# Slots of one tile in the LN1/V/first Q/K front, earlier request of the first expert's weights, and another order of the indirect DMAs in an attention + MoE layer

### Which function is being tuned?

```python
h = _layernorm(x) * (1 + ca) + sa
x = x + ga * attention(h, ...)      # inner layernorm, Q/K/V, causal softmax, W_o
h = _layernorm(x) * (1 + cb) + sb
x = x + gb * ffn(h, ...)

# attention: 16 heads of 64
xn = (xf - mu) * rsqrt(var + 1e-05) * ln_gamma + ln_beta
qkv = einsum('btd,ed->bte', xn, W_qkv)
scores = einsum('bqhd,bkhd->bhqk', Q, K) * scale      # causal mask, softmax
ctx = einsum('bhqk,bkhd->bqhd', A, V)
return einsum('btd,ed->bte', ctx, W_o)

# ffn: 8 experts, top 2 of each token
top_vals, top_idx = top_k(xf @ Wg, 2)
comb = one_hot(top_idx) x softmax(top_vals) * alpha
hdn = _layernorm(xf, ln_w[e], ln_b[e])
a = gelu(hdn @ fc1_w[e] + fc1_b[e])                   # 1024 -> 4096
y = a @ fc2_w[e] + fc2_b[e]                           # 4096 -> 1024
out = out + y * comb[:, e:e + 1]
```

### What does the change do?

LN1, V and the first Q/K, which went by groups of four tiles on every engine, go by slots of one tile (`FRONT` = 32 slots), with 8 buffers of `hn` where there were 4 and 6 of `xr` where there were 8. The loads of V's weights and the first Q/K weights stand behind GpSimd's memsets and no longer ahead of them. The preloads of A1 to A4 are issued at the step `pre`, behind the last product of scores and V, and the one of C1 at l2 step 17. In the expert loop gathers and biases are issued between weight loads, table and rows of unit s + 2 in slot s, and no longer at the head of the slot.

```diff
--- before.py
+++ after.py
-        hn = [at("hn%d" % i, (128, D), BF16, (120 + 2 * i) * kb) for i in range(4)]
+        hn = [at("hn%d" % i, (128, D), BF16, (120 + 2 * i if i < 4 else 144 + 2 * i) * kb) for i in range(8)]
         wst = [at("wst%d" % i, (128, ND * D), BF16, (40 + 16 * i) * kb) for i in range(2)]
         wst2 = at("wst2", (128, ND * D), BF16, 144 * kb)
-        xr = [at("xr%d" % i, (128, D), F32, (128 + 4 * i) * kb) for i in range(8)]
+        xr = [at("xr%d" % i, (128, D), F32, (128 + 4 * i) * kb) for i in range(6)]
...
-            for it in range(6):
-                g = it - 2
-                if 0 <= g < 4:
-                    e.wait_ge(*a_hx.at((g, 2)))
-                    e.wait_ge(*v_hx.at((g, 3)))
-                    if g == 0:
-                        e.wait_ge(*s_wv.at("all"))
-                        e.wait_ge(*a_mod.at(SA))
-                    for t in range(4 * g, 4 * g + 4):
-                        if t >= 2:
-                            e.wait_ge(*a_v.at(t - 2))
-                        for dc in range(ND):
-                            for half in range(2):
-                                ins = mm(SREG[t % 2][:, half * 512:half * 512 + 512],
-                                         hc(dc)[:, t * 128:(t + 1) * 128],
-                                         wv_sb[:, dc * D + half * 512:dc * D + half * 512 + 512],
-                                         dc == 0, dc == ND - 1)
-                        ins.then_inc(*t_v.up(t))
-                    qkv(0, 0, g, 2 * g)
-                    qkv(0, 1, g, 2 * g + 1)
-                g = it - 1
-                if 0 <= g < 4:
-                    e.wait_ge(*a_hn.at(4 * g + 3))
-                    for d2 in range(4):
+            for s in range(FRONT):
+                g, r = divmod(s - 8, 4)
+                if 0 <= g < 4 and r < 2:
+                    if r == 0:
...
+                t = s - 10
+                if 0 <= t < NQT:
+                    g = t // 4
+                    if t % 4 == 0:
+                        e.wait_ge(*a_hx.at((g, 2)))
+                        e.wait_ge(*v_hx.at((g, 3)))
+                    if t == 0:
+                        e.wait_ge(*s_wv.at("all"))
+                        e.wait_ge(*a_mod.at(SA))
+                    if t >= 2:
+                        e.wait_ge(*a_v.at(t - 2))
+                    for dc in range(ND):
+                        for half in range(2):
+                            ins = mm(SREG[t % 2][:, half * 512:half * 512 + 512],
+                                     hc(dc)[:, t * 128:(t + 1) * 128],
+                                     wv_sb[:, dc * D + half * 512:dc * D + half * 512 + 512],
+                                     dc == 0, dc == ND - 1)
+                    ins.then_inc(*t_v.up(t))
+                g, r = divmod(s - 12, 4)
+                if 0 <= g < 4 and r < 2:
+                    qkv(0, r, g, 2 * g + r)
...
+            def stats(t):
+                e.wait_ge(*s_xr[t % 6].at(t))
+                for half in range(2):
+                    e.bn_stats(bstx[t][:, 6 * half:6 * half + 6],
+                               xr[t % 6][:, 512 * half:512 * half + 512]).then_inc(*v_st.up())
+
+            def aggr(t):
+                e.bn_aggr(mvx[:, 2 * t:2 * t + 2], bstx[t][:]).then_inc(*v_st.up(("x", t)))
+
+            for s in range(FRONT):
+                g, r = divmod(s - 8, 4)
+                if 0 <= g < 4 and r < 2:
+                    d2 = 2 * r + 1
+                    if g == 0:
+                        e.wait_ge(*s_gb.at("all"))
+                    e.wait_ge(*t_tr.at((g, d2)))
+                    bank = OB[1].bitcast(BF16)
+                    for k in range(2):
+                        dc = 2 * d2 + k
+                        e.tensor_scalar(hc(dc)[:, g * 512:(g + 1) * 512],
+                                        bank[:, k * 512:k * 512 + 512],
+                                        gam_sb[:, dc:dc + 1], bet_sb[:, dc:dc + 1],
+                                        ALU.mult, ALU.add).then_inc(*v_hx.up((g, d2)))
+                if s < NQT:
+                    stats(s)
+                    done = v_st.now()
+                j = s - 2
+                if 0 <= j < NQT:
+                    if j == 0:
+                        e.wait_ge(*a_mod.at(CA))
+                        e.wait_ge(*a_mod.at(SA))
+                    if j >= 2:
+                        e.wait_ge(*v_h.at(("1", j - 2)))
+                    e.scalar_tensor_tensor(tf[j % 2][:], xr[j % 6][:], mvx[:, 2 * j:2 * j + 1],
+                                           ca_r[:], ALU.subtract, ALU.mult).then_inc(*v_t1.up(j))
+                if s < NQT:
+                    e.wait_ge(*done)
+                    aggr(s)
+                if 0 <= j < NQT:
+                    e.wait_ge(*v_t1.at(j))
+                    e.wait_ge(*a_rs.at(("1", j // 2)))
+                    if j >= 4:
+                        e.wait_ge(*a_hn.at(j - 4))
+                    e.scalar_tensor_tensor(h1[j % 4][:], tf[j % 2][:], rs1[:, j:j + 1], sa_r[:],
+                                           ALU.mult, ALU.add,
+                                           accum_out=s1[:, j:j + 1]).then_inc(*v_h.up(("1", j)))
...
+            for s in range(FRONT):
+                if s % 2 == 1 and s < NQT:
+                    e.wait_ge(*v_st.at(("x", s)))
+                    if s > 1:
+                        e.wait_ge(*a_rs.now())
+                    rsq(rs1[:, s - 1:s + 1], mvx[:, 2 * s - 1:2 * s + 2:2], ("1", s // 2))
+                if s == 1:
                     e.wait_ge(*t_md.at(CA))
                     e.activation(ca_r[:], SREG[0], AFT.Identity, bias=one_col[:]).then_inc(
                         *a_mod.up(CA))
                     e.wait_ge(*t_md.at(SA))
                     e.copy(sa_r[:], SREG[1]).then_inc(*a_mod.up(SA))
+                g, r = divmod(s - 8, 4)
+                if 0 <= g < 4 and r < 2:
+                    d2 = 2 * r
+                    e.wait_ge(*t_tr.at((g, d2)))
                     if g == 0:
+                        e.wait_ge(*s_gb.at("all"))
+                    bank = OB[0].bitcast(BF16)
+                    for k in range(2):
+                        dc = 2 * d2 + k
+                        e.activation(hc(dc)[:, g * 512:(g + 1) * 512],
+                                     bank[:, k * 512:k * 512 + 512], AFT.Identity,
+                                     bias=bet_sb[:, dc:dc + 1],
+                                     scale=gam_sb[:, dc:dc + 1]).then_inc(*a_hx.up((g, d2)))
+                t = s - 11
+                if 0 <= t < NQT:
+                    e.wait_ge(*t_v.at(t))
+                    va = vaug(t).rearrange("p (a c b) -> p a c b", c=3, b=64)
+                    ra = SREG[t % 2].rearrange("p (a c b) -> p a c b", c=2, b=64)
+                    e.copy(va[:, :, 0::2, :], ra).then_inc(*a_v.up(t))
+                t = s - 2
+                if 0 <= t < NQT:
+                    e.wait_ge(*v_h.at(("1", t)))
+                    if a_sq.n:
+                        e.wait_ge(*a_sq.now())
+                    e.activation(junk1[:], h1[t % 4][:], AFT.Square,
+                                 accum_out=s2[:, t:t + 1]).then_inc(*a_sq.up(("1", t)))
+                t = s - 4
+                if 0 <= t < NQT:
+                    if t % 2 == 0:
+                        e.wait_ge(*g_sm.at(("v", t // 2)))
+                        e.wait_ge(*a_rs.now())
+                        rsq(rs2[:, t:t + 2], e2[:, t:t + 2], ("2", t // 2))
+                        e.wait_ge(*g_sm.at(("n", t // 2)))
+                    if t >= 8:
+                        e.wait_ge(*t_tr.at(((t - 8) // 4, 3)))
+                    e.activation(hn[t % 8][:], h1[t % 4][:], AFT.Identity,
+                                 bias=nmr[:, t:t + 1], scale=rs2[:, t:t + 1]).then_inc(*a_hn.up(t))
+                g, r = divmod(s - 13, 4)
+                if 0 <= g < 4 and r < 2:
+                    if g == 0 and r == 0:
                         e.wait_ge(*g_zero.at("all"))
+                    qkv_out(0, r, g, 2 * g + r)
...
-            e.dma_start(wv_sb[:], wvT).then_inc(*s_wv.up("all", 16))
-            for i in range(4):
-                e.dma_start(wqk[i][:], wqkT[i // 2, i % 2]).then_inc(*s_wqk[i].up(i, 16))
-            for dst, src in ((tri[:], triF), (wg_sb[:], wgT), (iota_l[:], cst[:, 256:384])):
-                e.dma_start(dst, src).then_inc(*s_const.up("more", 16))
             e.wait_ge(*g_one.at("consts"))
             for kb_ in (*qq, *kk):
                 e.memset(kb_[64:128, :], 0.0).then_inc(*g_zero.up())
             e.wait_ge(*g_zero.now())
             for kb_ in kk:
                 e.memset(kb_[64:65, :], 1.0).then_inc(*g_zero.up("all"))
+            e.dma_start(wv_sb[:], wvT).then_inc(*s_wv.up("all", 16))
+            for i in range(4):
+                e.dma_start(wqk[i][:], wqkT[i // 2, i % 2]).then_inc(*s_wqk[i].up(i, 16))
+            for dst, src in ((tri[:], triF), (wg_sb[:], wgT), (iota_l[:], cst[:, 256:384])):
```

(94 more changed lines are left out.)

3 lines of the change are left out of this document (removed).

### Where does the old version spend its time?

One profiled execution on the slowest core, in us unless ns is written; L12 is line 12 of the kernel. 1 busy time (PEld: TensorE's weight loads), 2 busy tenths in 40 slices (PEclk: granted clock), 3 DMA queues, 4 the chain that ended last, 5 costly groups with the idle time before them and its releaser, 6 DMA issues.

```text
span 2422.9 us, 46088 instructions; the slowest of 8 cores (2329.5 to 2422.9 us)
## 1 busy us (share of the span) xinstructions
PE 1933.8 (80%) x16856; PEld 1189.9 (49%) x16856; DVE 816.7 (34%) x1604; ACT 906.5 (37%) x2027; POOL 747.4 (31%) x811
## 2 busy tenths in 40 slices
PE   2367898999999654512899999999998999999996
PEld 0122344444444322212776666666666666666663
DVE  1632777777777642430111111111111111111111
ACT  1443466767677434400433222222222222222220
POOL 5000131111111100111344444444444444444444
PEclk8687899999999877755999999999999999999998
DMA  9304112200000221298449978789989978766222
GB/s 180 86 0 70 25 21 45 45 1 10 10 10 11 86 83 70 87 169 145 77 81 154 161 137 151 128 165 151 164 149 159 165 133 153 118 99 110 29 23 35
DMA packets 92313, 223.93 MB, mean 92 GB/s; under 512 B 56336, under 2 KB 57088, under 8 KB 82880
## 3 DMA queue, kind: packets, MB, share of 16 engines
q0 software_dynamic: 71808, 191.39, 47.0%
q1 hardware_dynamic: 20288, 29.59, 3.9%
HBM read 1420.45 MB, written 33.03 MB: 600 GB/s over the span
## 4 chain that ended last, share of the span: by engine, by line
PE 70%; issue 9%; DVE 8%; DMA 5%; ACT 4%; another core or an unknown queue 2%; POOL 1%; DVEq 0%; ACTq 0%; SPq 0%; POOLq 0%
PE psS L480 36%; PE psP L480 18%; PE psO L480 15%; DMA wsl<-wt_A,idx_ws 3%; DVE pm L834 3%; DMA xg<-xn_d,idx_g 1%; DMA xr<-x_tok 1%; DVE bst L878 1%; DVE t L887 1%; PE psS L712 1%; ACT pt L1141 1%; ACT hn L1110 1%; DVE h L795 1%; ACT hT L1185 1%
## 5 line engine op out<-in xcount | busy, mean ns | idle before, releaser
L480 PE MATMUL psS<-xgT,wsl 128*128 128x128 bf16 x9984 | 613.0, 221 | 127.6 <-issue 77.2
L1218 ACT ACTIVATE a_A<-psS,stab 128x128 bf16<-128x128 f32 x1248 | 353.6, 371 | 906.4 <-PE psS L480 616.6
L480 PEld LDWEIGHTS psS<-xgT,wsl 128*128 128x128 bf16 x9984 | 581.5, 99 | 180.5 <-issue 147.5
L834 DVE TENSOR_REDUCE pm<-psP 128x1 f32<-128x512 f32 (+3 forms) x640 | 378.3, 608 | 166.1 <-PE psP L480 158.1
L1141 ACT ACTIVATE pt<-psS 128x1024 bf16<-128x1024 f32 (+1 forms) x320 | 282.5, 894 | 97.8 <-PE psS L480 93.0
L480 PE MATMUL psP<-wsl,a_A 128*128 128x512 bf16 x1248 | 307.2, 404 | 3.7 <-DMA wsl<-wt_D,idx_ws 3.3
L1340 POOL DMA_INDIRECT wsl<-wt_A,idx_ws x156 | 156.7, 1005 | 420.3 <-PE psS L480 395.3
L480 PE MATMUL psO<-wsl,a_A 128*128 128x512 bf16 x1248 | 282.0, 379 | 1.8 <-ACT a_A L1218 1.8
L480 PE MATMUL psP<-kk,qq 128*128 128x512 bf16 (+3 forms) x640 | 219.3, 360 | 62.5 <-DVE pm L834 32.1
L480 PE MATMUL psS<-qq,kk 128*128 128x512 bf16 (+3 forms) x640 | 185.1, 360 | 42.0 <-ACT pt L1141 37.5
L480 PEld LDWEIGHTS psP<-wsl,a_A 128*128 128x128 bf16 x1248 | 126.3, 104 | 154.4 <-issue 38.9
(11 more groups left out here) (185 smaller groups left out, 1652.2 us busy)
## 6 DMA issues: line engine op xcount, KB each, us to landing
wst<-wmodR POOLq DMA_DIRECT2D x6, 2048.0 KB, 14.7
xr<-x_tok SPq DMA_DIRECT2D x16, 512.0 KB, 6.0
x_in<-x_tok SPq DMA_DIRECT2D x16, 512.0 KB, 3.3
out<-x SPq DMA_DIRECT2D x32, 256.0 KB, 2.4
wsl<-wt_A POOLq DMA_DIRECT2D x4, 2048.0 KB
wqk<-wqkT POOLq DMA_DIRECT2D x16, 256.0 KB, 4.6
qq<-mrs SPq DMA_DIRECT2D x256, 0.2 KB, 1.7
xn_d<-xn SPq DMA_DIRECT2D x16, 256.0 KB, 2.0
```

What stands on the lines that cost most here:

```text
L480: return e.matmul(o, lhsT, rhs, start=start, stop=stop, skip_group_check=True)
L834: e.reduce_max(pm[b % 2][:, col:col + 1], PA[ci % 2][:, 0:n], axis=AX).then_inc(*v_pa.up(ci))
L1218: e.activation(dst[:, k * 128:(k + 1) * 128], FB[nf % 3][:, fl * 128:(fl + 1) * 128], AFT.Gelu_apprx_tanh, bias=stab[u % 6][:, bc:bc + 1]) ...
```

### How fast was the old version?

| what | before |
|---|---|
| median of 3 runs | 2414.13 us (2403.93 to 2451.12) |
| profiled execution | 2424.5 us |
| its span, slowest core (5) | 2422.9 us |
| spans of cores 0 to 3 | 2329.5 to 2342.6 us |
| spans of cores 4 to 7 | 2369.1 to 2422.9 us |
| PE busy | 1933.8 us, 80% |
| DVE, ACT, POOL busy | 816.7, 906.5, 747.4 us |
| the two `wst` and four `wst2` loads, 2048 KB each | median 14.7 us from issue to landing |
| the `wv_sb` load, 2048 KB | 50.0 us from issue to landing |

### What happened to the run time?

Faster: a run takes 4.1% less time than it did.

The changed kernel takes 2311.99 us (median of 4 runs, 2304.74 to 2315.10). Its ratio to the kernel before is 0.959, with a 95% interval of 0.954 to 0.965: about 98 us less, where the prediction had 52 us less and 2325 us as its lowest time.

The account below looks back on a forecast made before the run. From 60 to 230 us it took no engine as full, groups of four tiles waiting on each other; in the transition, loads queued behind late preloads. Sum: 2414 - 22 - 30 = 2362 us, range 2325 to 2398 us.

Parts of the forecast that it names:

- The expert loop, counted as nothing: Expert loop: the re-spread indirect DMAs were counted as nothing.
- The front, 22 us: Front of the kernel: an earlier LN1 start and slots give 24 us together, taken as 22 for latencies inside slots.
- An earlier start of 12 us: Front: V's weights, a 2 MB load of 14.7 us, leave the first queue, so LN1 starts about 12 us earlier.
- the slots were to need 145 us instead of 157: Front: 16 tiles at PE's 5.9 us plus a fill of about ten slots at 5 us need 145 us, not 157.
- The transition, 30 us to be gained: Transition: four preloads start 41 us earlier, at 989.0 us; the chain gives back about 34 us, less 4 for stores.
- a collision with stores: Transition: stores of normalised rows meet the earlier preloads, priced at 4 us.
- its worst case: Stores hold up ACT's last tiles and slots run at 6.5 us, leaving 15 and 5 us of gain: 2394 us.
- The gathered rows' wait of 32.2 us: Transition: rows gathered at 1068.0 us wait 32.2 us behind the preloads, which would now be through when the gather is issued.
- The wait for the second unit's first stage: Transition: another 34.2 us in the queue behind the preloads, part of the wait the earlier request was to shorten.

### Why was the prediction right in direction and too small?

The main cause of the measured gain is the new order of the indirect DMAs in the expert loop. In the kernel before, GpSimd issued six of them without a pause at the head of a slot, and PE on cores 4 to 7 then stood still for about 2 us in all within a stage, 50 to 76 us over the loop; as the metric is the slowest core, that is what counted. With the old order put back into the changed kernel it took 2373 us instead of 2312. With three of the four small DMAs left out of the kernel before, and nothing else touched, that took 2322 to 2325 us instead of 2415 to 2442, with the stops gone (17 us of this show on cores 0 to 3 too and are due to the work left out). With the early preloads undone and the small DMAs spread the kernel took 2284 to 2287 us; put in a row in the middle of the slot, they brought stops at that place and 2319 to 2341 us.

Point by point:

- **The expert loop, counted as nothing: this is the step that failed most.** The prediction gave no reason for the nothing. In the kernel before, PE of core 5 waited 3.3 us for the down stages' weights in the loop and stood 76.1 us in stops without a named release, and the table of spans had cores 4 to 7 at 2369 to 2423 us against 2330 to 2343 for cores 0 to 3. The order was worth 61 us as measured by undoing it in the changed kernel (2373 against 2312 us), and 82 us or more between the kernel with the new front alone (2368 and 2392 us) and that with front and order (2284 to 2287 us).
- **The front, 22 us: half of what it gave, and one of its two mechanisms was wrong.** It gave 46 us. An earlier start of 12 us was expected from taking V's weights out of the first queue. The start was 20.4 us earlier, but not by that: the rows `ca_r` and `sa_r`, which the first multiplication needs, were ready at 48.4 us before and at 48.8 after, and the fifth tile of x landed at about 58 us in both. The kernel before took the statistics of tiles 4 to 7 ahead of its first multiplication, at 69.3 us, and the slots don't. From there the slots were to need 145 us instead of 157 and needed 131.1, so this part gave 25.9 us where 12 were forecast, less 2 for latencies. The sum multiplied 16 tiles by 5.9 us, PE's busy time for a tile in a stretch where the granted clock averaged 0.77. With PE kept busy the clock rose to 0.96 and PE's work shrank to 5.3 us for a tile, which is 9 of the 14 us that were missed; the other 5 aren't traced. With the new front alone cores 0 to 3 ended 47 us earlier.
- **The transition, 30 us to be gained: wrong sign.** The early request costs. The four 2 MB loads met stores of `x`, whose buffer the next tile waits for, and one of these waited 42.5 us. The prediction named a collision with stores, but priced it at 4 us in its sum and left 5 us of gain in its worst case. With the request put back the kernel took 2284 to 2287 us, 26 us less, of which 12.6 are seen in the transition's chain of core 0. With the old order of the small DMAs the early request cost cores 0 to 3 13 us. The gathered rows' wait of 32.2 us did go, as forecast. The wait for the second unit's first stage, which the prediction wanted to be rid of, stayed at 32.5 us: the loads of C2, D1 and D2 are issued ahead of that stage's load on the same queue, and those the change didn't move.
- **The sum.** 22 + 30 + 0 = 52 us were forecast. By the medians of the kernels that part the change, the front gave 41 on the slowest core (2421 to 2380), the order 94 (to 2286), and the early preloads took 26 back (to 2312). The last kernel was timed at another time than the first three, beside a kernel before at 2414, so these add up to 109 us where the change itself measured about 98. The forecast of faster by over 2% came true, at a time under the lowest that the range held, and by luck: the largest part of the gain was not in the sum, and a large term of the sum had the wrong sign. The terms aren't independent: with the order alone, behind the old front, the kernel took 2392 to 2394 us, 28 us less than the kernel before beside it, with 31 and 49 us of stops left on cores 4 and 5. So the order takes the lag of cores 4 to 7 away only together with the new front; why is not shown.

What stays open is what holds PE in a stop, and why mostly cores 4 to 7. The trace shows no release, only that the stops go with rows of indirect issues. Such a row isn't enough: on core 0 of the kernel before nine issues follow one another 0.30 us apart (from 1532.25 us) and PE doesn't stop. Nor are cores 0 to 3 exempt: core 1 of the changed kernel, its slowest, has 13.3 us of stops in the loop, while cores 4 to 7 have 0.2 us at most. A rival is a late block of PE's instructions, as a stop in mid-stage needs no semaphore. The Trainium skill (Runtime: NRT & Kernel Launch, Instruction fetch mechanics) has instructions fetched in 16 KiB blocks by a DMA queue of the sequencer's own, at a cost "mostly hidden". The block size agrees with this trace: the profile lists 143 packets of instructions with 2.34 MB, 16.4 KB each, on the same 16 DMA engines that serve the rest. Their times speak against them as the cause. On core 5 of the kernel before, none of these packets moved from 1457 to 1470 us, while PE stopped from 1463.2 to 1466.4 us as in the other slots, and in other slots the nearest packet stood anywhere from 7 us ahead of the first stop to 4.5 us behind it. Why the same new order left stops in one profiled run and none in another isn't known either.

### What carries over to other kernels?

Look at the spans of all cores before any sum: when one die lags at the same clock, the metric lies in what only those cores have, and idle time put down to "issue" is a term of the sum like any other. Where GpSimd issues indirect DMAs, look whether they stand in rows of four and more while PE works, even where each is small and nobody waits for its data, and try them singly between other waits; here that was worth 61 us or more behind the new front and 28 us behind the old one. A large load asked for earlier is not free if the work it overtakes still stores through small packets and reuses the buffers of those stores: asking for it later was 26 us faster here. Another buffer for the stores would be the other way; no run tried it. And before an early start is put down to a shorter queue, look when the data landed in both kernels: here it landed at the same time, and the order of VectorE's own work was what changed.

### What did the runs show of the hardware that was not expected?

- PE stops within a stage, with no wait in the program, beside rows of three to six indirect DMA issues of GpSimd, about 1.0 us each with 0.27 us between them, beginning 3 to 7 us after the row's first issue: in the kernel before 50 to 76 us over the loop on each of cores 4 to 7, none on cores 0 to 3; in the changed kernel 13.3 us on core 1 and 0.2 us at most on cores 4 to 7. From 1200 to 1800 us of the kernel before the granted clock was 0.99 on core 0 and 0.97 on core 5.
- A 256 KB store of 2 KB packets took 36.1 us to land beside four 2 MB loads of 14.5 KB packets on another queue, against 2.5 us where the loads were asked for later. Over 30 us of this the two queues moved 312 and 313 packets.
